# The attention output leaves in transfers of 192 KB with 1.5 KB runs, where it left in transfers of 768 KB with 6 KB runs

### What is the reference?

```python
q = einsum('nchw,oc->nohw', x, wq) + bq      # 64 channels
k = einsum('nchw,oc->nohw', x, wk) + bk      # 64 channels
v = einsum('nchw,oc->nohw', x, wv) + bv      # 512 channels
e_row = einsum('ncyx,ncyi->niyx', q, k)
e_col = einsum('ncyx,ncix->niyx', q, k)      # its diagonal is set to -1e30
attn = softmax(concatenate([e_row, e_col], axis=1), axis=1)
a_row, a_col = attn[:, :w], attn[:, w:]
out = einsum('niyx,ncyi->ncyx', a_row, v) + einsum('niyx,ncix->ncyx', a_col, v)
return gamma * out + x
```

### What was edited?

OUT_RQ is the number of blocks that one store of the output takes. With 4 a store moves 128 partitions x 1536 f32, 6 KB in one run on each partition, and a chunk takes six of them. With 1 a store moves 128 partitions x 384 f32, 1.5 KB on each partition, and a chunk takes 24. The bytes, the order and the wait ahead of each chunk stay.

```diff
-OUT_RQ = 4
+OUT_RQ = 1
```

### What did one profiled run look like?

The page is one execution under the profiler, slowest core; times in us unless marked ns, Lnnn a source line. Parts: engine busy times, 40 slices in busy tenths (PEclk is TensorE's granted clock), DMA queues, the critical chain, the costliest instruction groups (busy, mean ns, idle before and its releaser), DMA issues.

```text
span 542.6 us, 10410 instructions; the slowest of 8 cores (537.1 to 542.6 us)
## 1 busy us (share of the span) xinstructions
PE 444.8 (82%) x3903; PEld 295.7 (54%) x3903; DVE 381.8 (70%) x690; ACT 261.9 (48%) x620; POOL 94.3 (17%) x138
## 2 busy tenths in 40 slices
PE   1689999999989999998899999999888699771000
PEld 0245454554544555553577777777888689771000
DVE  4888999999868888886577677766678687861000
ACT  2357777777765666663566666666631121100000
POOL 1011222222242222201111111111122212100000
PEclk9989999999999999998999999999898987876555
DMA  8438676776544787775598988889999999969998
GB/s 217 158 105 234 197 234 206 220 223 198 169 140 139 215 214 224 223 212 158 152 259 206 237 225 220 206 222 232 253 263 263 270 271 253 252 174 357 346 356 296
DMA packets 120962, 122.06 MB, mean 225 GB/s; under 512 B 6736, under 2 KB 112720, under 8 KB 120912
## 3 DMA queue, kind: packets, MB, share of 16 engines
q1 hardware_dynamic: 89664, 76.65, 52.1%
q10 hardware_dynamic: 31248, 44.75, 27.5%
HBM read 76.55 MB, written 44.83 MB: 224 GB/s over the span
## 4 chain that ended last, share of the span: by engine, by line
PE 60%; DVE 10%; DMA 9%; ACT 5%; issue 2%; SPq 2%; ACTq 1%; POOL 0%; DVEq 0%
PE bank L1081 27%; PE pair L1202 11%; PE pair L1066 10%; DMA col_tile<-v_dram 6%; PE pair L1247 5%; PE pair L1100 3%; ACT col_exp L720 2%; DVE xl_mid L804 2%; PE pair L1177 2%; DVE planes L1041 2%; DMA col_in<-col_exp_dram 2%; ACT xh_mid L611 1%; DVE stats L943 1%; DMA planes<-in_x 1%; PE bank L1247 1%
## 5 line engine op out<-in xcount | busy, mean ns | idle before, releaser
L1202 PE MATMUL pair<-roww,v_tile 128*128 128x192 f16 x864 | 77.2, 249 | 3.3 <-DMA v_tile<-v_dram 2.7
L1202 PEld LDWEIGHTS pair<-roww,v_tile 128*128 128x128 f16 x864 | 73.1, 99 | 8.9 <-DVE roww L1003 2.4
L817 DVE SCALAR_TENSOR_TENSOR v_tile<-bank,v_tile 128x512 f16<-128x512 f32 x72 | 49.2, 684 | 29.2 <-ACT v_tile L656 28.6
L1247 PE MATMUL pair<-colw,col_tile 96*128 96x96 f16 x960 | 57.6, 226 | 11.2 <-issue 6.3
L656 ACT ACTIVATE v_tile<-bank 128x512 f16<-128x512 f32 x72 | 42.5, 591 | 43.6 <-PE bank L1081 42.4
L1247 PEld LDWEIGHTS pair<-colw,col_tile 96*128 96x128 f16 x960 | 53.6, 110 | 12.8 <-DVE planes L1041 7.6
L1016 DVE SCALAR_TENSOR_TENSOR planes<-pair,u_row,planes 128x384 f32<-128x384 f32 x96 | 55.2, 613 | 6.3 <-PE pair L1202 3.7
L1041 DVE SCALAR_TENSOR_TENSOR planes<-pair,u_col,planes 128x384 f32<-128x384 f32 x80 | 46.8, 611 | 17.1 <-PE pair L1247 16.8
L629 ACT ACTIVATE planes<-planes,gbv 128x384 f32<-128x384 f32 x96 | 50.9, 604 | 0.0
L604 ACT ACTIVATE xh<-planes,sc_tab 128x1536 f16<-128x1536 f32 x24 | 37.8, 1576 | 25.6 <-DVE sc_tab L792 25.4
L797 DVE SCALAR_TENSOR_TENSOR xl<-planes,sc_tab,xh 128x768 f16<-128x768 f32 x48 | 46.6, 1010 | 0.7 <-ACT xh L604 0.7
(11 more groups left out here) (145 smaller groups left out, 828.1 us busy)
## 6 DMA issues: line engine op xcount, KB each, us to landing
v_dram<-v_tile SPq DMA_DIRECT2D x72, 256.0 KB, 3.7
col_tile<-v_dram SPq DMA_DIRECT2D x48, 384.0 KB, 15.6
out<-planes ACTq DMA_DIRECT2D x24, 768.0 KB, 17.3
planes<-in_x ACTq DMA_DIRECT2D x40, 384.0 KB, 4.1
v_tile<-v_dram SPq DMA_DIRECT2D x52, 256.0 KB, 5.7
planes<-in_x SPq DMA_DIRECT2D x32, 384.0 KB, 5.5
x_mid<-in_x ACTq DMA_DIRECT2D x28, 256.0 KB, 4.6
row_exp_dram<-row_st SPq DMA_DIRECT2D x24, 144.0 KB, 3.2
```

The costliest lines, as they stand in the source:

```text
L817: dve.scalar_tensor_tensor(out=v_tile[tile_slot(q)][:, :, 1, :], in0=v_ps[q % 2].rearrange("p (g c) -> p g c", g=CH), scalar=1.0 / P_SCALE ...
L1202: last = pe.matmul(into[:, j * S:(j + 2) * S], v[:, g, half, :], roww[b % 2][:, a, 2 * j:2 * j + 2, :].rearrange("p s n -> p (s n)"), star ...
L1247: last = pe.matmul(c_ps[t % CB][:, r * S:(r + 1) * S], v[:, r, half, :], colw[j % CW][:, a, r * S:(r + 1) * S], start=i == 0, stop=i == 2)
```

### How fast was the old version?

| what | before |
|---|---|
| time, median of 3 runs | 546.62 us (544.53 to 547.07) |
| the profiled execution's own time | 544.43 us |
| its span, slowest core | 542.6 us (cores 537.1 to 542.6) |
| PE busy | 444.8 us, 82% |
| DVE busy | 381.8 us, 70% |
| stores of the output | 24 x 768 KB, issued 486.3 to 516.1 us, median 17.3 us from issue to landing |
| HBM read, written | 76.55 MB, 44.83 MB |

### What happened to the run time?

About level: a run takes 0.46% more time than it did.

With the change the kernel took 547.12 us (median of 20 runs) beside 544.92 us for the kernel before, taken alongside. The ratio is 1.0046, with a 95% interval from 1.0026 to 1.0066: slower by 0.46%, about 2.5 us (1.4 to 3.6). The ratio leaves disturbed executions out, which the medians don't.

A forecast was written before the change was run, and what follows sets the result against it. The prediction took the full DMA engines to bound the last 56 us: stores of 50.9 us for bytes plus 12.7 us for packets, 63.6 us, 9.6 us more, cut to 6.4 us, giving 553.0 us, range 545.5 to 560.5 us.

The forecast's parts named there:

- Where the change acts: Last 56 us: only this stretch is touched, with compute done and 16 full DMA engines writing the output at 351 GB/s.
- The packets: Output stores: packets go from 3456 to 13824 at about 15 ns each, 9.6 us more, taken as 6.4 us.
- The short point of the line: Queue 10's other 27792 packets, averaging 55 ns for 931 bytes; with the output's 250 ns for 5463 bytes, 15 ns each.
- The second estimate: Output stores at the rate of the starting loads, 302 to 309 GB/s: 61.9 us at 305 GB/s, 8 us more.
- Issuing: Output stores: 96 issues need about 36 us against some 60 us of transfers, so issuing should not bound.
- The prediction's other side: Output stage: memory's bytes bound it, 351 GB/s stays, finer pieces spread evenly: 546 or 543 us; within 0.5% 0.26, faster 0.06.

### Why was the prediction wrong, and what the change really cost?

The prediction was 553.0 us, 6.4 us more than the kernel before; measured were 547.12 us beside 544.92 us, about 2.5 us more. The 547.12 us do lie in the stated 545.5 to 560.5 us, but by the width of that range: the price of the packets and the bound were both wrong.

**Where the change acts: right.** The prediction said that only the last 56 us are touched, where the 16 DMA engines of each core write 18.9 MB with nothing else at work. Over eight cores the first store was issued at 484.6 us before and 484.0 after, and the stage behind it went from 55.47 to 56.91 us.

**The packets: counted right, priced wrong. This is the step that failed.** The prediction took 15 ns of engine time for each packet, from a line through two averages of ScalarE's queue in the kernel before: the output's own packets, and all other packets of that queue, which are shorter. That gave 9.6 us more, cut to 6.4. With the kernel on one core alone, where no other core stores beside it, 24 transfers moved 424 GB/s with 6 KB runs and 401 with 1.5 KB runs, which is 4.5 ns for each packet and 37 ns for each 1000 bytes. The 9216 added data packets at 4.5 ns over 16 engines are 2.6 us of engine time; at 15 ns they would be 8.6. The short point of the line was at fault. Its packets of 1536 bytes came from stretches mixed with loads and stores of other kinds and took 86 ns on average, beside 73 ns for those of the changed kernel's output. Other cores don't explain the 15 ns: on one core the same two averages are 209 and 50.5 ns (250 and 55 on eight), and the line through them still gives 18 ns. The other cores did slow the output's long packets, and with them the line's price for bytes (23.2 GB/s for each engine, where 37 ns for 1000 bytes are 27). The second estimate, the 302 to 309 GB/s of the loads at the start, failed as the other cores were in it: the stretch from 8 to 12 us, 309 GB/s with eight cores at work, ran at 371 GB/s on one core.

**The main cause of the small outcome: most of even that engine time is hidden.** The prediction said that whatever slows the packets lengthens the kernel one for one, and added the packets' time on top of the bytes' time, as if the engines were the bound. They aren't. The same store ran at 351 GB/s for each core with eight cores at work and at 424 GB/s with one, so a bound shared by the cores holds the engines back, and much of a packet's extra time fits into the room below it. With 1.5 KB runs alone, still in 24 transfers, the data took 53.9 us beside 53.6 us, and the kernel's ratio was 1.0019 (0.9999 to 1.0040); on one core the same edit cost 2.7 us. The whole change cost 5.0 us on one core, and on eight 1.6 us of data time and a ratio of 1.0046 (1.0026 to 1.0066).

**Issuing: the room was much smaller than said.** The prediction took 374 ns an issue and 36 us for 96. They took 49.8 us, 0.51 to 0.52 us apart, a ceiling of about 380 GB/s. On one core this was the bound (386 GB/s, a transfer landing 2.0 us after its issue). On eight it cost at the start, where the queue isn't yet filled: the first tenth of the output took 5.20 us, not 4.82, and with two issuing queues 4.98.

**The prediction's other side: right in its first half.** It said that the end might be bound by the memory's bytes and stay at 546 us, or fall to 543 since finer pieces spread more evenly. The first is near what was found, a bound that the cores share; that it is the memory was not shown by a run, and the rate did fall a little. The second was the wrong way: the last hundredth of the output took 1.66 us after and 1.08 before, with a few engines working on alone.

**What is left of the 0.46%.** Of the 1.6 us of data time, 0.4 us lie in the first tenth, 0.6 us in the eight middle tenths and 0.6 us in the last hundredth. With the runs cut to 1.5 KB but the 24 transfers kept, 0.3 us of it showed, all in the middle. The rest, 1.3 us, came with the number of transfers. Taking the pace of issue away, with two queues, didn't cure it (ratio 1.0047, last hundredth 2.22 us), so for the most part it isn't the pace; what it is wasn't shown, as the kernel that was to double the transfers became bound by issue. Two things narrow it. Each transfer brings 16 small packets of 4 bytes, 10 ns each after the change; the 1152 more are 0.7 us of engine time by estimate, and no run takes them apart from the rest. And the long end needs more than many transfers: it took 0.84 us with 192 transfers that left the engines gaps, and 0.53 us with 96 on one core. These parts come from one profiled execution of each kernel, and the intervals of the two ratios overlap, so the division is likely rather than settled. Short runs aren't free either: with 768 B in 24 transfers the ratio was 1.0084 (1.0054 to 1.0114) and the data took 2.4 us more than with 6 KB.

### What carries over to other kernels?

Ask of a stretch with full DMA engines what fills them. A share of 1.0 can mean engines that wait on bandwidth shared with the other cores, and then a cost of an engine's own, such as shorter runs, is mostly hidden until its rate comes near the shared one; a run of the store on one core alone shows the room. Take the price of a packet from packets of the same kind in the same surroundings: averages over mixed stretches made it three times too dear here. Keep the pace of issue in the sum, too: a transfer of 192 KB each 0.52 us is 380 GB/s, and transfers of 96 KB, even from two queues, left the engines at 251 to 300 GB/s. And compare a tail from its own first instruction over all cores, not by the spans.

### What did the runs show of the hardware that was not expected?

- An output transfer over 128 partitions in one piece each was issued in 0.48 us, 0.51 to 0.52 us apart, when the queue had room; over every fourth partition, a quarter of the rows, it took longer, 0.62 us, and over every second partition 0.61 to 0.63 us.
- A packet's own time at full rate, on one core: 234 ns for 6 KB and 65 ns for 1.5 KB. The share of the engines reads 1.02 with the first and 1.07 with the second, and 1.10 with 768 B on eight cores, so by estimate the records of neighbouring packets overlap by 2 to 4 ns; a full engine must be recognised by the level for its packet size.
- Splitting the same transfers over two queues didn't shorten the store; its last hundredth took 2.22 us, against 1.66 us with one queue and 1.08 us with 24 long transfers.
